# Turning the MLP loop round: the first four gate and up steps of each unit move to the iteration ahead

**Trace summary.** The page is one execution under the profiler, slowest core; times in us unless marked ns, Lnnn a source line. Parts: engine busy times, 40 slices in busy tenths (PEclk is TensorE's granted clock), DMA queues, the critical chain, the costliest instruction groups (busy, mean ns, idle before and its releaser), DMA issues.

```text
span 1408.4 us, 31757 instructions
## 1 busy us (share of the span) xinstructions
PE 1338.3 (95%) x10706; PEld 1083.6 (77%) x10706; DVE 855.8 (61%) x1813; ACT 738.5 (52%) x2813; POOL 433.1 (31%) x574
## 2 busy tenths in 40 slices
PE   7978999999997899999999999989999999998999
PEld 6844555555554799999788888879988888887999
DVE  4754566666667757657455555566656555557664
ACT  2333676566767622213756556663366655657422
POOL 1344666556665100000123223311003222323000
PEclk9989999999998899999999999999999999999999
DMA  5230000000000200000100000001001000000000
GB/s 182 86 122 3 5 5 5 4 0 4 4 1 1 98 1 0 0 1 1 65 5 5 4 4 4 0 16 83 0 1 65 5 4 7 4 0 1 9 22 30
DMA packets 13494, 30.30 MB, mean 22 GB/s; under 512 B 2528, under 2 KB 9056, under 8 KB 12768
## 3 DMA queue, kind: packets, MB, share of 16 engines
q1 hardware_dynamic: 13408, 29.23, 6.0%
HBM read 27.13 MB, written 2.10 MB: 21 GB/s over the span
## 4 chain that ended last, share of the span: by engine, by line
PE 58%; issue 22%; POOL 12%; DVE 5%; ACT 2%; POOLq 0%; DVEq 0%; ACTq 0%
PE bank L986 51%; PE bank L999 6%; POOL p L1951 4%; POOL kbd L1951 2%; POOL xT L1951 1%; POOL xn L1916 1%; POOL kbd L1932 1%; DVE pT L1381 1%; DVE stats L1411 1%; POOL o L1951 1%; POOL rstd L1898 1%; POOL kbd L1942 1%; ACT p L1744 1%; DVE nmax L1486 0%; DVE x_all L1611 0%
## 5 line engine op out<-in xcount | busy, mean ns | idle before, releaser
L1486 DVE TENSOR_REDUCE nmax<-bank 128x4 f32<-128x512 f32 x256 | 165.8, 686 | 105.0 <-PE bank L986 103.5
L1381 DVE COPY pT<-bank 128x512 f32<-128x512 f32 x256 | 164.4, 681 | 99.7 <-PE bank L999 99.2
L986 PE MATMUL bank<-w_ff_rounded,hT_rounded 128*128 128x256 f32 x944 | 216.4, 284 | 0.4 <-ACT w_ff_rounded L1858 0.4
L1744 ACT ACTIVATE p<-bank,nmax 128x128 f32<-128x128 f32 x512 | 181.0, 396 | 56.1 <-DVE nmax L1486 56.1
L1951 POOL TENSOR_TENSOR p<-p,rshare 128x512 f32<-128x512 f32 x128 | 131.7, 1049 | 224.8 <-DVE rshare L1493 224.8
L986 PE MATMUL bank<-xT_rounded,w_ff_rounded 128*128 128x256 f32 x864 | 196.8, 285 | 2.5 <-ACT w_ff_rounded L1858 2.5
L986 PE MATMUL bank<-xn_rounded,w_ff_rounded 128*128 128x256 f32 x608 | 172.7, 284 | 0.0
L986 PE MATMUL bank<-xT_rounded,kbd_rounded 128*128 128x256 f32 x608 | 172.5, 284 | 0.0
L986 PEld LDWEIGHTS bank<-w_ff_rounded,hT_rounded 128*128 128x128 f32 x944 | 162.3, 191 | 0.8 <-issue 0.5
L986 PEld LDWEIGHTS bank<-xT_rounded,w_ff_rounded 128*128 128x128 f32 x864 | 149.5, 193 | 3.0 <-DVE xn_rounded L1548 2.7
L986 PE MATMUL bank<-kbd,hT 64*128 64x128 f32 (+2 forms) x1280 | 142.8, 351 | 3.0 <-ACT p L1744 2.8
(11 more groups left out here) (167 smaller groups left out, 2988.0 us busy)
## 6 DMA issues: line engine op xcount, KB each, us to landing
ctxT<-in_ctxT SPq DMA_DIRECT2D x32, 128.0 KB, 2.4
w_ff<-in_w1b SPq DMA_DIRECT2D x6, 640.0 KB, 6.4
w_att<-in_w2a SPq DMA_DIRECT2D x1, 3072.0 KB
w_att<-in_w3a SPq DMA_DIRECT2D x1, 3072.0 KB
w_att<-in_w1a SPq DMA_DIRECT2D x1, 2304.0 KB
hT<-in_xT SPq DMA_DIRECT2D x8, 256.0 KB, 3.1
o<-in_x SPq DMA_DIRECT2D x8, 256.0 KB, 2.8
w_ff<-in_w2b SPq DMA_DIRECT2D x1, 2048.0 KB, 7.8
```

The costliest lines, as they stand in the source:

```text
L986: return pe.matmul(dst, lhsT, rhs, start=first, stop=last)
L1381: dve.tensor_copy(dst, src).then_inc(sems[s[0], "copied"], 1)
L1486: dve.tensor_reduce(nmax[:, s[4], :], bank[:, :].rearrange("p (h t) -> p h t", h=QUAD), AX_X, ALU.max, negate=True).then_inc(sems[s[0], "m ...
L1744: t = act.activation(p[:, part], bank[:, part], ACT.Exp, bias=nmax[:, g, j:j + 1], accum_out=rsum[:, g, j:j + 1])
```

**Timings so far.**

- median of 3 executions: 1410.89 us (1408.68 to 1411.82)
- the profiled execution, its own time: 1410.18 us
- its span in the profile: 1408.4 us
- instructions in the span: 31757
- mean granted clock of TensorE: 0.987 of 2.4 GHz

**Reference program.**

```python
h = rms_norm(x)
for e in (0, 1):
    hidden[e] = silu(h @ gate[e]) * (h @ up[e])
x = x + where(mask, hidden[0] @ down[0], hidden[1] @ down[1])
```

**Patch.**

`pre_mlp1` now holds, for both units, the two turns and the first four steps (`gate1` and `up1` of expert 0, chunk pairs 0 and 1). `hidden` drops these four. A loop body is then: the other seven steps of A, the other seven of B, down.0, the first four of A for the iteration ahead, down.1, the first four of B for the iteration ahead. The turns of A ahead stand among B's seven steps, those of B among A's first four; norms, scales and ends move along. The prologue, which stands in entry 2 of `ORDER`, therefore has all four turns and eight hidden steps, and the last iteration in entry 3 has eight hidden steps and two turns less. Entries 2 and 3 are written anew as a whole. The banks of the MLP are shifted by three. What is computed is the same.

```diff
--- before.py
+++ after.py
@@ -243,8 +243,16 @@
     return [("spread_cross", u, b) for b in range(ROWS)]
 
 
+def turns_mlp1(u):
+    return [("xvT2", u), ("xlT2", u)]
+
+
+def first_hidden1(u):
+    return [(k, u, 0, j) for j in range(2) for k in ("gate1", "up1")]
+
+
 def pre_mlp1(u):
-    return [("xvT2", u), ("xlT2", u)]
+    return [s for v in range(UNITS) for s in turns_mlp1(v) + first_hidden1(v)]
 
 
 def pre_attn2(u):
@@ -295,12 +303,21 @@
         for e in range(EXPERTS):
             steps += [(k, u, e, j) for j in range(2) for k in ("gate1", "up1")]
             steps += [("up1", u, e, 2), ("half1", u, e, 2)]
-        return steps + [("up1", u, 1, PRODUCTS), ("half1", u, 1, PRODUCTS)]
+        return (steps + [("up1", u, 1, PRODUCTS), ("half1", u, 1, PRODUCTS)])[len(first_hidden1(u)):]
 
     h = len(hidden(A_))
+    if pre == pre_mlp1(A_):
+        norm_a, scale_a, norm_b, scale_b = ahead(*norms)
+        half = len(pre) // 2
+        turns_a, first_a, turns_b, first_b = (ahead(*part) for u in range(UNITS) for part in
+                                              (turns_mlp1(u), first_hidden1(u)))
+        return weave([here(s) for s in hidden(A_) + hidden(B_)] + [here(("down", A_))] + [[s] for s in first_a]
+                     + [here(("down", B_))] + [[s] for s in first_b],
+                     ([norm_a, norm_b], h // 2, h // 2 + 1), ([scale_a], h + 1, h + 1), (turns_a, h + 6, h + 7),
+                     ([scale_b], 2 * h - 1, 2 * h - 1), (turns_b, 2 * h + 1, 2 * h + 2),
+                     (here(("end", A_)), 2 * h + 2, 2 * h + 2), (here(("end", B_)), 2 * h + 6, 2 * h + 6))
     cut = pre.index(("q2", A_, 0)) if ("q2", A_, 0) in pre else len(pre)
     return weave([here(s) for s in hidden(A_) + hidden(B_) + [("down", A_), ("down", B_)]],
-                 (here(*pre_mlp1(B_)), 3, 4),
                  (ahead(*norms[0:2]), h, h + 4),
                  (ahead(*norms[2:3]), 2 * h, 2 * h),
                  (here(("end", A_), ("end", B_)), 2 * h, 2 * h + 1),
@@ -413,6 +430,9 @@
             others = [s for s in jobs if s not in of_scores + mixes]
             self.bank = {s: i % QUAD for i, s in enumerate(of_scores)} | {s: BANKS - 1 for s in mixes}
             self.bank |= {s: QUAD + i % (BANKS - QUAD - 1) for i, s in enumerate(others)}
+        if index == 2:
+
+            self.bank = {s: (i + 3) % BANKS for i, s in enumerate(jobs)}
         if index in (3, 5):
 
             of_scores = [s for s in jobs if s[0] == "scores"]
@@ -464,44 +484,45 @@
     2: """
...
-        scores_cross.cross.1.0.0 scores_cross.cross.1.0.1 scores_cross.cross.1.0.2 cdense.0.1 spread_cross.1.1
-        round.experts.5 scores_cross.cross.1.0.3 share_cross.cross.1.0.0 split.experts.4 norm_mlp.0
-        scores_cross.cross.1.1.0 scores_cross.cross.1.1.1 share_cross.cross.1.0.2 end.0 finish.experts.3
-        scale_mlp.0 split.experts.5 turn_cross.cross.1.0.0 turn_cross.cross.1.0.1 finish.experts.4
-        scores_cross.cross.1.1.2 mix_cross.cross.1.0.0 scores_cross.cross.1.1.3 finish.experts.5
-        share_cross.cross.1.1.0 turn_cross.cross.1.0.2 norm_mlp.1 round.experts.6 round.experts.7
-        turn_cross.cross.1.0.3 split.experts.6 round.experts.8 split.experts.7 finish.experts.6
-        share_cross.cross.1.1.2 mix_cross.cross.1.0.1 coT.1.0 turn_cross.cross.1.1.0 round.experts.9
-        turn_cross.cross.1.1.1 mix_cross.cross.1.1.0 split.experts.8 scale_mlp.1 finish.experts.7
-        turn_cross.cross.1.1.2 round.experts.10 turn_cross.cross.1.1.3 split.experts.9 cdense.1.0
-        mix_cross.cross.1.1.1 finish.experts.8 half.1 round.experts.11 coT.1.1 split.experts.10 cdense.1.1
-        finish.experts.9 split.experts.11 xvT2.0 end.1 finish.experts.10 xlT2.0 finish.experts.11
...
+        scores_cross.cross.1.0.0 coT.0.1 scores_cross.cross.1.0.1 spread_cross.1.1 scores_cross.cross.1.0.2
+        split.experts.3 finish.experts.2 scores_cross.cross.1.0.3 cdense.0.1 round.experts.5 end.0
+        share_cross.cross.1.0.0 norm_mlp.0 scores_cross.cross.1.1.0 split.experts.4 scores_cross.cross.1.1.1
+        share_cross.cross.1.0.2 turn_cross.cross.1.0.0 turn_cross.cross.1.0.1 finish.experts.3 scale_mlp.0
+        split.experts.5 finish.experts.4 finish.experts.5 scores_cross.cross.1.1.2 scores_cross.cross.1.1.3
+        share_cross.cross.1.1.0 mix_cross.cross.1.0.0 round.experts.6 turn_cross.cross.1.0.2
+        turn_cross.cross.1.0.3 round.experts.7 norm_mlp.1 split.experts.6 mix_cross.cross.1.0.1 round.experts.8
+        share_cross.cross.1.1.2 split.experts.7 finish.experts.6 coT.1.0 turn_cross.cross.1.1.0
+        turn_cross.cross.1.1.1 round.experts.9 split.experts.8 mix_cross.cross.1.1.0 scale_mlp.1
+        finish.experts.7 turn_cross.cross.1.1.2 round.experts.10 turn_cross.cross.1.1.3 split.experts.9
+        cdense.1.0 mix_cross.cross.1.1.1 finish.experts.8 half.1 round.experts.11 split.experts.10
+        finish.experts.9 split.experts.11 coT.1.1 xvT2.0 xlT2.0 xvT2.1 xlT2.1 up1.0.0.0 up1.0.0.1 gate1.0.0.0
+        finish.experts.10 gate1.0.0.1 cdense.1.1 end.1 gate1.1.0.0 finish.experts.11 round.experts.12 up1.1.0.0
+        round.experts.13 gate1.1.0.1 up1.1.0.1 split.experts.12 round.experts.14 split.experts.13
...
     3: """
-        gate1.0.0.0 up1.0.0.0 xvT2.1 up1.0.0.1 up1.0.0.2 norm_ln.0 gate1.0.0.1 xlT2.1 half1.0.0.2 gate1.0.1.0
-        up1.0.1.0 up1.0.1.1 up1.0.1.2 half1.0.1.2 up1.0.1.3 gate1.0.1.1 half1.0.1.3 gate1.1.0.0 up1.1.0.0
-        gate1.1.0.1 scale_ln.0 up1.1.0.1 up1.1.0.2 up1.1.1.0 gate1.1.1.0 half1.1.0.2 up1.1.1.1 half1.1.1.2
-        up1.1.1.2 gate1.1.1.1 half1.1.1.3 norm_ln.1 round.q.0 up1.1.1.3 down.0 end.0 round.q.1 split.q.0 k2.0.0
-        round.q.2 k2.0.1 scale_ln.1 split.q.1 k2.0.2 finish.q.0 round.q.3 nT2_low.0 nT2.0 split.q.2 finish.q.1
-        k2.0.3 split.q.3 down.1 mrow.0 finish.q.2 finish.q.3 end.1 q2.0.0 round.o.0 q2.0.1 q2.0.2 q2.0.3
...
+        norm_ln.0 up1.0.0.2 half1.0.0.2 up1.0.1.0 up1.0.1.1 gate1.0.1.0 up1.0.1.2 norm_ln.1 scale_ln.0
+        half1.0.1.2 up1.0.1.3 gate1.0.1.1 half1.0.1.3 gate1.1.1.0 up1.1.0.2 up1.1.1.0 up1.1.1.1 half1.1.0.2
+        half1.1.1.2 up1.1.1.2 gate1.1.1.1 half1.1.1.3 up1.1.1.3 round.q.0 down.0 round.q.1 split.q.0 round.q.2
+        k2.0.0 split.q.1 k2.0.1 scale_ln.1 end.0 finish.q.0 round.q.3 k2.0.2 nT2_low.0 split.q.2 mrow.0 nT2.0
+        finish.q.1 split.q.3 down.1 end.1 k2.0.3 finish.q.2 finish.q.3 q2.0.0 q2.0.1 q2.0.2 round.o.0 round.o.1
+        v2.0.0.0 q2.0.3 scores.media.0.0.0 scores.media.0.0.1 split.o.0 round.o.2 k2.1.0 k2.1.1 nT2.1 k2.1.2
...
```

More of the change, by code:

```diff
@@ L466 @@
     2: """
-        scores_cross.cross.0.0.0 mix.self.1.0.0 turn.self.1.0.2 turn.self.1.0.3 scores_cross.cross.0.0.1
-        share.self.1.1.2 mix.self.1.0.1 ctx.1.0 turn.self.1.1.0 turn.self.1.1.1 scores_cross.cross.0.0.2
+        mix.self.1.0.0 scores_cross.cross.0.0.0 turn.self.1.0.2 turn.self.1.0.3 scores_cross.cross.0.0.1
+        mix.self.1.0.1 share.self.1.1.2 ctx.1.0 turn.self.1.1.0 turn.self.1.1.1 scores_cross.cross.0.0.2
         mix.self.1.1.0 scores_cross.cross.0.0.3 share_cross.cross.0.0.0 turn.self.1.1.2 turn.self.1.1.3
-        scores_cross.cross.0.1.0 scores_cross.cross.0.1.1 mix.self.1.1.1 round.experts.0 share_cross.cross.0.0.2
@@ L471 @@
[L471 to L475, removed]
@@ L476 @@
-        turn_cross.cross.0.1.2 turn_cross.cross.0.1.3 split.experts.2 cdense.0.0 half.0 mix_cross.cross.0.1.1
-        cq.1 coT.0.1 finish.experts.1 cv.1 round.experts.4 split.experts.3 finish.experts.2
-        scores_cross.cross.1.0.0 scores_cross.cross.1.0.1 scores_cross.cross.1.0.2 cdense.0.1 spread_cross.1.1
-        round.experts.5 scores_cross.cross.1.0.3 share_cross.cross.1.0.0 split.experts.4 norm_mlp.0
-        scores_cross.cross.1.1.0 scores_cross.cross.1.1.1 share_cross.cross.1.0.2 end.0 finish.experts.3
@@ new lines @@
+        scores_cross.cross.0.1.0 mix.self.1.1.1 round.experts.0 ctx.1.1 scores_cross.cross.0.1.1
+        share_cross.cross.0.0.2 round.experts.1 turn_cross.cross.0.0.0 scores_cross.cross.0.1.2
+        turn_cross.cross.0.0.1 scores_cross.cross.0.1.3 dense.1.0 share_cross.cross.0.1.0 dense.1.1 norm_cross.1
+        mix_cross.cross.0.0.0 turn_cross.cross.0.0.2 turn_cross.cross.0.0.3 mix_cross.cross.0.0.1 coT.0.0
+        split.experts.0 scale_cross.1 round.experts.2 split.experts.1 share_cross.cross.0.1.2
@@ new lines @@
+        turn_cross.cross.0.1.0 turn_cross.cross.0.1.1 finish.experts.0 ck.1 spread_cross.1.0 nT.1
+        round.experts.3 split.experts.2 mix_cross.cross.0.1.0 turn_cross.cross.0.1.2 turn_cross.cross.0.1.3
+        cdense.0.0 mix_cross.cross.0.1.1 cq.1 half.0 finish.experts.1 round.experts.4 cv.1
+        scores_cross.cross.1.0.0 coT.0.1 scores_cross.cross.1.0.1 spread_cross.1.1 scores_cross.cross.1.0.2
+        split.experts.3 finish.experts.2 scores_cross.cross.1.0.3 cdense.0.1 round.experts.5 end.0
@@ new lines @@
+        finish.experts.10 gate1.0.0.1 cdense.1.1 end.1 gate1.1.0.0 finish.experts.11 round.experts.12 up1.1.0.0
```

(11 more changed lines are left out.)

8 lines of the change are left out of this document (removed).

**Outcome.** The kernel needs nearly the same time, 0.21% less.

The changed kernel takes 1409.2 us (median of 20, 1403.2 to 1410.8) against 1411.7 for the kernel before on the same chip (median of 20, 1408.7 to 1413.6): a ratio of 0.9979, 95% interval 0.9973 to 0.9986, so 2 to 4 us less, at the edge of what a measurement tells from no change. The forecast was 1406.4. The profiled execution took 1409.78, its span 1407.9; TensorE is again busy 95% of it.

A forecast was written before the change was run, and what follows sets the result against it. TensorE, busy 95%, was taken as the bound, with only idle time ahead of the MLP able to shrink. 3.1 (MLP) + 1.4 (last mix) + 0 (behind the MLP) = 4.5 less gave 1406.4 us, range 1403.6 to 1411.2.

The forecast's parts named there:

- the media seam: Between MLP and media attention: steps keep their places but k2.0.3, which goes behind down.1; nothing, within 1 us either way.
- faster: Whole kernel: a time below 1408.1 us, more than 2.8 us under the kernel before; chance 0.63.
- same: Whole kernel: a time within some 0.2%, 2.8 us, of the kernel before; chance 0.27.
- Turning the loop, 3.1: From the last cross mix's end to the last down.0: eight hidden steps moved ahead shorten 185.83 to 182.8 us, 3.1 less.
- the rival in which VectorE is late in every trip: MLP loop: scale_mlp.0 ends 5 us late, TensorE waits 2.6 in each of three trips; 1414.2 us, chance 0.10.
- the first trip waits: First MLP trip: unit A's turns need scale_mlp.0, with VectorE late; nothing to 1.8 us, taken as 0.5.
- The turn to the first hidden step: MLP prologue: from the first turn to the end of its low part, ahead of up1.0.0.0, takes 2.46 us.
- The slow stretch, 1.5 of it: First hidden steps: some 16 matmuls at 1.2 GHz go to full speed as the idle time ahead falls; 1.5 us.
- The rival of the slow clock: TensorE still meets its first dense matmuls at 1.2 GHz; price 1.5, with 0.6 less from the tail: 1408.5, chance 0.22.
- gate1.1.0.1, 0.1: MLP prologue: this step waits for bank 5 until end.1 has run, between 0 and 0.5 us, taken as 0.1.
- The last mix 1.4 earlier: Gated loop's tail: end.0 moved ahead on VectorE brings the last mix 0.8 to 2.0 us earlier, taken as 1.4.
- The rival in which the tail hides nothing: Gated loop's tail: POOL's order fixes the last mix and the turn waits 1.2 longer; gain 1.9, 1409.0 us, chance 0.14.

The follow-up runs named there:

- run 5: Changed kernel with the old gated-loop tail order and gate, up, gate, up in the MLP prologue; 1405.81 us, ratio 0.9967 to the kernel before.
- run 3: Changed kernel with the old order of the gated loop's tail up to round.experts.11; 1406.65 us, ratio 0.9974 to the kernel before.
- run 4: Changed kernel with the MLP prologue's first steps as gate, up, gate, up instead of up, up, gate, gate; 1406.38 us, ratio 0.9970 to the kernel before.
- run 6: run 5 with end.0 moved ahead of share_cross.cross.1.0.0 in the gated loop's tail; 1406.60 us, ratio 0.9978 to the kernel before.
- 9: run 6 with scale_mlp.0 moved behind share_cross.cross.1.1.0 on VectorE; 1405.97 us, ratio 0.9968 to the kernel before.
- run 1: Kernel before with only the new order of the media seam, from down.0 on; 1409.55 us, ratio 0.9991 to the kernel before.

**Why the prediction was right, and where it was wrong.**

The sign and the range held, but the sum of 4.5 (3.1 + 1.4 + 0) came out as 2.56 from other terms: 0.2 for MLP and tail, 2.3 for the media seam. That is luck in large part. The range, up to 1411.2, takes in no change at all (1410.9), and what the change is named for gave next to nothing as it was built; a seam that the sum put at nothing made the sign. The likeliest outcome by the prediction's own words, faster (below 1408.1, 0.63), did not come: 1409.2 is what it counts as same (0.27).

- **Turning the loop, 3.1: the mechanism was right.** With its two side costs removed (run 5) it gave 2.96, that is 5.26 less the 2.30 of the seam; with the old tail alone (run 3) 1.4. A trip stays at 49.1 (528.24, 577.30 and 626.36 for the same step of three trips), so the rival in which VectorE is late in every trip falls; the first trip waits 0.75 where I took 0.5. The turn to the first hidden step takes 2.62 in run 3 (467.39 to 470.01) for 2.46.
- **The slow stretch, 1.5 of it: right in that it went**, in after and in run 3. The Trainium skill (TensorE: Matmul & The Clock Gate, "What's actually happening") calls the half rate the default, which only recent activity releases. Hidden steps at half behind a wait of 2.46 before and at full behind one of 0.41 after fit it; but in the tail of after the clock stays at half with TensorE busy 19.38 of 23.70 us, while run 3 has the full clock back after 17.00 with 12.01 busy. The rival of the slow clock, beside which that rule stands, falls with the first hidden steps at 1.00.
- **gate1.1.0.1, 0.1: the step that failed.** I let the table load fall "before the first activation, while TensorE does its first three steps". It waits as its activation does. The 1.3 that I named as the price of a lost cover is what was measured, 1.33. Two ups ahead of the first gate left the load uncovered. The rest of this term was right: `end.1` ends at 480.94, and without the 1.28 would end 9.3 behind the first hidden step, just when TensorE gets there (480.99 less 1.33), as forecast with 9.0 and 9.2; that is an estimate from the rows above. With the first gate ahead the wait is gone (run 4).
- **The last mix 1.4 earlier: the step that failed in sign.** In the changed kernel the turn comes only 0.4 earlier from the fixed point (449.44 after, 449.43 before): it waits for POOL's share, as I said, but I took the share's end from before, and in the new order the share itself starts 1.2 later, 0.9 by ScalarE and 0.3 by `end.0` ahead of it. With the old tail the turn did come 1.29 earlier (run 6), and that was lost too: I followed the chain past it on TensorE and POOL and left out that VectorE's copies stand behind `scale_mlp.0` (runs 6, 9). The new tail cost 1.1 instead: 0.2 at the last mix, and 0.9 behind it at the half clock (run 3). Which of its many exchanges delays the mix stays open.
- **The media seam, "nothing, within 1": the step that failed by most.** I listed one step that changed places; the whole order was new. The old order's waits of 0.78, 1.19 and 0.86 have no term in the sum, because I took that stretch as covered; the new order is worth 2.30 (run 1).
- The rival in which the tail hides nothing gave 1409.0, which is the measured time, but its account (3.1 less a longer turn, and no gain elsewhere) is not what happened.
